# A two-layer cross-attention kernel: a prologue reordered, with layer 1's keys and values made later

## The chip, the cores and the metric

The kernel runs on one core of one Trainium2 chip. Its time is device microseconds for one execution. Lower is better.

## The reference: what is computed

Two cross-attention layers follow each other, for 4 batches of 1024 queries of width 256, with 16 heads of width 16. Both layers attend to the same context of 64 keys per batch.

```python
# layer 0
query, key, value = q @ Wq.T + bq, ctx @ Wk.T + bk, ctx @ Wv.T + bv      # split into 16 heads
attn = softmax(where(mask, -inf, query @ key.T / 4))
x = layer_norm(q + (attn @ value) @ Wo.T + bo) * gamma + beta
# layer 1, queries from x, keys and values from the same context, causal mask
att = softmax(causal(Q @ K.T / 4)) @ V
att = layer_norm(att + x) * ln_g + ln_b
out = gelu(att @ W1.T + b1) @ W2.T + b2 + att
```

## The kernel before, in words

**Tiles and steps.** The 4096 queries are cut into 8 tiles of 512 (two to a batch, channels on the partitions). A four-stage pipeline works on up to four tiles at once: in one `step`, tile `tx` goes through layer 0's attention, `ty` (one tile older) through layer 1's attention, `tv` through the first feed-forward product and `to` through the second. `tn` is the next tile, which is loaded and whose queries are made. `run_steps` (L300) writes out the first three steps, loops over pairs of steps, and writes out the last ones. The first step has `tx` alone (the code calls it `first`); the second has `tx` and `ty`.

**Order.** Each engine has its own written-out instruction stream (L321 SyncE, L451 TensorE, L863 ScalarE, L1078 VectorE, L1321 GpSimd); engines meet only at semaphores, and each runs its stream in order. SyncE issues nearly all transfers, ScalarE a few at the start.

**Precision.** A product in full precision is made of three matmuls: the rounded part times the rounded part, and each rounded part times the other's remainder (`product_half`, L462). So each weight and activation exists as `_hi` and `_lo`. A matmul on plain 32-bit data counts as two instructions in the trace.

**The prologue.** SyncE issues 19 loads in a row (L402 to L419): layer 0's key weights, query weights, x, the mask, value weights, constants, then all other weights, with w1 and w2 (1 MB each) at the end. ScalarE loads the context four times over (L867), because `ctx2` holds each batch's 64 keys twice side by side. TensorE makes layer 0's keys from `ctx2` into `psA` (`keys`, L473), the first of four blocks of values (`context_values`, L481; the value bias is added by a third product with a row of ones, L487), then the queries of tile 0 (`q0`, L538), and a second block of values. ScalarE rounds the keys (`kt_hi`, L879) and VectorE makes their remainder (`kt_lo`, L1093); GpSimd rounds x and makes its remainder (L1325, L1332) and spreads the keys by head (`kb_hi`, L1346).

**What the scores wait for.** Scores are computed twice. The first pass (`scores_max`, L567, from `kb_hi`) only finds each head's maximum, on VectorE (`maximum`, L1170); `turn_max` (L584) transposes the maxima. The second (`scores_pair`, L597) uses queries and keys stacked in `qs` and `ks`. For these SyncE stores `kt_hi` and `kt_lo` to memory in 4 transfers (`store_keys`, L365), waits for them, reads them back in 6 (`stack_keys`, L372), and then copies the queries in 8 transfers for `q_hi` and 4 for `q_lo` (`stack_queries`, L342).

**The first step.** Between the four rounds of `scores_max` TensorE makes the other blocks of layer 0's values, layer 1's keys (`keys_1`, L499) and layer 1's four value blocks (L796 to L803). ScalarE evicts layer 1's keys and both layers' values (L883, L920). After the attention come `folds(0)` (bias products with `wq1` and a centring matrix, L509), `mean_x` (L557), the output projection (`out_proj_half`, L630), `folds(1)` (32 instructions with `w1`), and a wait for `bias_ready` (L839), before the queries of tile 1 (L844). VectorE reaches that bias (`folded_biases(1)`, L1309) after the remainders of `wq1`, `w1` and `w2` (L1307, L1308).

Of the kernel before, what the change touches and what calls it, by code (L numbers as in the profile page):

```python
# [38 lines left out]
P = 128  # L39
# [27 lines left out]
for _n, _w in (("ident", P), ("center", KC * D), ("select", PAIRS * P), ("tile", HC * KEYS),  # L67
               ("head", HC), ("half", 2 * DH), ("causal", KEYS)):
    CCOL[_n] = (at, _w)
    at += _w  # L70
# [8 lines left out]
def constants():  # L79
# [9 lines left out]
    for k in range(KC):  # L89
        part("center")[:, k * D:(k + 1) * D] = np.eye(D)[k * P:(k + 1) * P] - 1.0 / D  # L90
# [48 lines left out]
def build(nc, xT, ctxT, maskT, wqT0, wkT0, wvT0, woT0, wqT1, wkT1, wvT1, w1T, w2T, vecs, bvs, consts, outT):  # L139
    with ExitStack() as ctx:  # L140
# [69 lines left out]
        with ExitStack() as prologue:  # L210
            def raw(name, shape, dt=F32):
                return prologue.enter_context(nc.sbuf_tensor("raw_" + name, [P] + shape, dt))

            raw_wq0, raw_wk0, raw_wv0 = raw("wq0", [KC, D]), raw("wk0", [KC, D]), raw("wv0", [KC, D])
            raw_wo, raw_wq1 = raw("wo", [KC, D]), raw("wq1", [KC, D])
            raw_wk1, raw_wv1 = raw("wk1", [KC, D]), raw("wv1", [KC, D])
            raw_w1, raw_w2 = raw("w1", [KC, FF]), raw("w2", [FG, D])
            ctx2 = raw("ctx", [KC, B, 2, KEYS])
            raw_const = {m: raw(m, [CCOL[m][1]]) for m in ("center", "tile", "select", "causal")}
            bv, one_row = raw("bv", [2 * D])[0:1, :], raw("one_row", [P])[0:1, :]  # L220
            raw_max_rows = res[:].rearrange("p c (q s) -> p (c q) s", s=P)
            kt_lo = [raw(f"kt{l}_lo", [KC, B, KEYS], F32R) for l in range(2)]
        n_hi = [sb(f"n{l}_hi", [P, KC, TOK], F32R) for l in range(2)]
# [14 lines left out]
        res_free = sem("res_free")  # L238
        set_up, ones_set = sem("set_up"), sem("ones_set")
# [56 lines left out]
        KV_COUNT = {"kt0": 1, "v0": 2, "kt1": 3, "v1": 4, "bias0": 5, "bias1": 6}  # L296
# [25 lines left out]
        def _(sp):  # L322
# [83 lines left out]
            load("tile", raw_const["tile"][:], const("tile"))  # L406
            load("head", head[:], const("head"))
            load("half", half[:], const("half"))
            load("wo", raw_wo[:], chunked(woT0))
            load("ident", ident[:], const("ident"))  # L410
            load("wk1", raw_wk1[:], chunked(wkT1))
            load("wv1", raw_wv1[:], chunked(wvT1))
            load("select", raw_const["select"][:], const("select"))
            load("max_rows", raw_max_rows[Q_MAX:Q_MAX + 2, 0, :], const("select")[0:2, 0:P])
            load("center", raw_const["center"][:], const("center"))
            load("wq1", raw_wq1[:], chunked(wqT1))
            load("w1", raw_w1[:], chunked(w1T))
            load("causal", raw_const["causal"][:], const("causal"))
            load("w2", raw_w2[:], chunked(w2T))  # L419

# [3 lines left out]

            def step(tn, tx, ty, tv, to):
# [26 lines left out]
        def _(pe):  # L452
# [20 lines left out]
            def keys(l, raw_w, out):  # L473
                for m in range(KC):
                    for k in range(KC):
                        last = pe.matmul(out[:, m, 0:B * KEYS].rearrange("p (b s) -> p b s", b=B),
                                         raw_w[:, k, m * P:(m + 1) * P], ctx2[:, k, :, 0, :],
                                         start=k == 0, stop=k == KC - 1)
                last.then_inc(kv_ready, 1)

            def context_values(l, raw_w, out, b):  # L481

                dst = out[:, b // 2, (b % 2) * D:(b % 2 + 1) * D]
                for k in range(KC):
                    pe.matmul(dst, ctx2[:, k, b, :, :].rearrange("p j s -> p (j s)"), raw_w[:, k, :],
                              start=k == 0, stop=False)
                last = pe.matmul(dst, one_row, bv[:, l * D:(l + 1) * D], start=False, stop=True)  # L487
                if b == B - 1:
                    last.then_inc(kv_ready, 1)

# [4 lines left out]

            pe.wait_ge(loaded["wk0"], 16)
            pe.wait_ge(loaded["ctx"], 16 * 2 * KC)
            keys(0, raw_wk0, psA)
            def keys_1():  # L499
                pe.wait_ge(loaded["wk1"], 16)  # L500
                pe.wait_ge(v2_ready, 1)
                keys(1, raw_wk1, psF)

            def values_1(b):
                if b == 0:
                    pe.wait_ge(loaded["wv1"], 16)
                context_values(1, raw_wv1, psP, b)

            def folds(part):  # L509

                if part == 0:
                    pe.wait_ge(loaded["vec"], 16)
                    pe.wait_ge(loaded["center"], 16)
                    pe.wait_ge(loaded["wq1"], 16)
                    wait(pe, pr_ready[0], PAIRS)
                    for m in range(KC):
                        fold(psS[:, 0, :], m, raw_wq1, lambda k: col("be0", k), m)
                        fold(psS[:, 0, :], KC + m, raw_const["center"][:].rearrange("p (k o) -> p k o", k=KC), lambda k: col("bo0", k), m)
                        last = fold(psS[:, 0, :], 2 * KC + m, raw_const["center"][:].rearrange("p (k o) -> p k o", k=KC), lambda k: col("be0", k), m)
                else:  # L520
                    pe.wait_ge(loaded["w1"], 16)
                    for g in range(FG):
                        last = fold(psS[:, 1, :], g, raw_w1, lambda k: col("be1", k), g)
                last.then_inc(kv_ready, 1)
# [59 lines left out]
            def turn_max(l, t, tx, ty):  # L584
# [45 lines left out]
            def out_proj_half(t, m, k, ty):  # L630
# [5 lines left out]
                elif k == 0:  # L636
                    wait(pe, q_lo_ready[1], ty.count(KC, m + 1))
                last = product_half(psA[:, m, :], wo_hi[:, k, m * P:(m + 1) * P], wo_lo[:, k, m * P:(m + 1) * P],
# [4 lines left out]
            def attention(l, t, tn, tx, ty, tv, to):  # L643
# [29 lines left out]
                elif l == 0 and ty is None:  # L673
                    pe.wait_ge(v2_ready, 2)
                elif l == 1 and tv is not None:
# [7 lines left out]
                scores_pair(l, t, 7)  # L683
                if woven:
# [86 lines left out]
            def step(tn, tx, ty, tv, to):  # L771
# [4 lines left out]
                first = ty is None  # L776
# [14 lines left out]
                for i in range(SUB):  # L791
# [4 lines left out]
                    if first:  # L796
                        if i == 0:
                            for b in range(2, B):
                                context_values(0, raw_wv0, psF, b)
                        else:  # L800
                            if i == 1:
                                keys_1()
                            values_1(i - 1)  # L803
# [4 lines left out]
                if first:  # L808
                    values_1(B - 1)
                    pe.wait_ge(consts_ready, len(raw_const) - 1)  # L810
                    pe.wait_ge(max_rows_ready, 1)
                turn_max(0, tx, tx, ty)
                if to is not None:
# [7 lines left out]
                for i in range(SUB):  # L821
# [4 lines left out]
                    if i == 0 and first:  # L826
                        folds(0)
# [19 lines left out]
            pe.wait_ge(loaded["wv0"], 16)  # L847
            pe.wait_ge(loaded["bv"], 16)
            pe.wait_ge(set_up, 1)
            context_values(0, raw_wv0, psF, 0)  # L850
            pe.wait_ge(kt_lo_ready, KC)
            for m in range(KC):
                q0(Tile(0, 0), m)
            context_values(0, raw_wv0, psF, 1)
# [9 lines left out]
        def _(act):  # L864

            act.dma_start(vec[:], vecs).then_inc(loaded["vec"], 16)
            for j in range(2):  # L867
                for k in range(KC):
                    act.dma_start(ctx2[:, k, :, j, :], ctxT[k * P:(k + 1) * P, :].rearrange("p (b s) -> p b s", b=B)
                                  ).then_inc(loaded["ctx"], 16)  # L870
            act.dma_start(bv, bvs).then_inc(loaded["bv"], 16)

            act.preload_act_table_set("natural_log_exp_and_others")
            act.wait_ge(loaded["wq0"], 16)
            act.copy(wq0_hi[:], raw_wq0[:]).then_inc(wh_ready, 1)
            act.wait_ge(loaded["vec"], 16)
            act.wait_ge(kv_ready, KV_COUNT["kt0"])
            for m in range(KC):
                act.activation(kt_hi[0][:, m], psA[:, m, 0:B * KEYS].rearrange("p (b s) -> p b s", b=B), ACT.Identity,  # L879
# [572 lines left out]
```

## Time and profile before

| | us |
|---|---|
| median of three runs | 556.31 (555.43 to 558.42) |
| the profiled execution, its own time | 556.26 |
| its span, first to last instruction | 554.4 |
| outside the span | 1.9 |
| TensorE busy | 499.2 (90%) |
| VectorE, ScalarE, GpSimd busy | 331.0, 303.0, 202.1 |

The span runs from the first to the last instruction. The clock that the throttle granted to TensorE averages 0.951 of full speed. The first 74 us are the prologue and the first step; from then on the pipeline fills.

### The profile page before, as it was taken

To read this page: it belongs to the slowest core of one execution; us is meant where nothing else is said; L and a number is where in the kernel's file an instruction comes from. 1 tells how busy PE (TensorE), PEld (TensorE's weight loads), DVE (VectorE), ACT (ScalarE), POOL (GpSimd) and SP (SyncE) were. 2 spreads that over 40 slices of the span, in tenths; PEclk is the share of its full clock that TensorE was granted. 3 is DMA by queue.
4 is the path that set the end of the run, shared out by engine and by line. 5 is a ranking of instruction groups with operands and counts; after the bars stand their busy time and mean duration, and the time that the engine had idled before them with its cause. 6 is when DMAs were issued, how large, how long until landed. Compare 5 with 4: busy or idle time off the path is not lost.

```text
span 554.4 us, 7017 instructions
## 1 busy us (share of the span) xinstructions
PE 499.2 (90%) x2256; PEld 330.1 (60%) x2256; DVE 331.0 (60%) x460; ACT 303.0 (55%) x461; POOL 202.1 (36%) x160
## 2 busy tenths in 40 slices
PE   1997688695899999999999999999999998968997
PEld 1663644352466667766666667676667674515776
DVE  2533754648574877488748774786578655744310
ACT  1226215253588358735883587448844884336680
POOL 5130400034036333661273327611843154003652
PEclk9999688697899999999999999999999998978999
DMA  8770042506040525042504350334033310230011
GB/s 268 232 193 0 1 100 69 128 4 154 1 114 4 116 93 124 8 111 83 114 4 101 104 116 14 90 102 101 15 76 90 90 28 1 61 94 1 0 40 38
DMA packets 38385, 42.70 MB, mean 77 GB/s; under 512 B 17747, under 2 KB 21205, under 8 KB 38358
## 3 DMA queue, kind: packets, MB, share of 16 engines
q1 hardware_dynamic: 36100, 41.82, 29.4%
q10 hardware_dynamic: 2258, 0.54, 0.5%
q8 instruction: 14, 0.23, 0.2%
q14 instruction: 13, 0.11, 0.1%
HBM read 11.67 MB, written 5.24 MB: 31 GB/s over the span
## 4 chain that ended last, share of the span: by engine, by line
PE 78%; DVE 8%; ACT 4%; SPq 3%; DMA 3%; issue 3%; POOL 1%; ACTq 0%; DVEq 0%
PE psP L457 9%; PE psP L458 8%; PE psP L459 8%; PE psS L608 6%; PE psA L464 5%; PE psS L579 5%; PE psA L466 4%; PE psA L465 4%; PE psF L702 4%; PE psF L624 3%; PE psP L624 3%; PE psF L627 3%; PE psS L612 3%; PE psP L627 3%; PE psS L581 2%
## 5 line engine op out<-in xcount | busy, mean ns | idle before, releaser
L1395 POOL TENSOR_TENSOR h_lo<-h_f,h_hi 128x512 fp32r<-128x512 f32 x64 | 86.4, 1363 | 172.9 <-ACT h_hi L933 172.6
L1174 DVE TENSOR_REDUCE mx<-psS 128x8 f32<-128x512 f32 x128 | 82.5, 685 | 24.3 <-PE psS L581 12.6
L952 ACT ACTIVATE probs<-psS 128x512 f32<-128x512 f32 x128 | 69.8, 593 | 40.4 <-PE psS L612 14.5
L579 PE MATMUL psS<-kb_hi,q_hi 128*128 128x512 f32 x128 | 57.6, 484 | 5.5 <-DVE mx L1174 4.4
L608 PE MATMUL psS<-qs,ks 128*128 128x512 f32 x128 | 54.4, 445 | 7.7 <-DMA qs<-nmx 4.9
L457 PE MATMUL psP<-n_hi,w_hi 128*128 128x512 f32 x128 | 52.4, 409 | 0.6 <-DVE n_lo L1214 0.6
L927 ACT ACTIVATE h_f<-psP,b1f 128x512 f32<-128x512 f32 x64 | 43.9, 686 | 12.8 <-PE psP L459 9.0
L458 PE MATMUL psP<-n_lo,w_hi 128*128 128x512 f32 x128 | 50.3, 393 | 0.0
L459 PE MATMUL psP<-n_hi,w_lo 128*128 128x512 f32 x128 | 50.1, 392 | 0.0
L608 PEld LDWEIGHTS psS<-qs,ks 128*128 128x128 f32 x128 | 24.6, 194 | 33.4 <-issue 14.5
L457 PE MATMUL psP<-h_hi,w_hi 128*128 128x512 f32 x96 | 41.8, 436 | 0.0
L933 ACT CAST h_hi<-h_f 128x512 fp32r<-128x512 f32 x64 | 39.8, 621 | 1.8
L579 PEld LDWEIGHTS psS<-kb_hi,q_hi 128*128 128x128 f32 x128 | 25.3, 198 | 23.8 <-DVE mx L1174 12.7
L459 PE MATMUL psP<-h_hi,w_lo 128*128 128x512 f32 x96 | 37.7, 392 | 0.0
L458 PE MATMUL psP<-h_lo,w_hi 128*128 128x512 f32 x96 | 37.6, 392 | 0.0
L1182 DVE TENSOR_TENSOR att<-psP,rinv 128x512 f32<-128x512 f32 x16 | 11.1, 692 | 40.9 <-ACT rinv L968 40.9
L1214 DVE TENSOR_TENSOR n_lo<-n,n_hi 128x1024 fp32r<-128x1024 f32 x16 | 19.5, 1221 | 22.9 <-ACT n_hi L982 22.9
L457 PEld LDWEIGHTS psP<-n_hi,w_hi 128*128 128x128 f32 x128 | 24.2, 189 | 15.0 <-issue 4.3
L1325 POOL TENSOR_SCALAR x_hi<-x_raw 128x1024 fp32r<-128x1024 f32 x8 | 9.2, 1146 | 63.2 <-PE psF L563 44.5
L1382 POOL TENSOR_TENSOR zsum<-h_f 128x512 f32<-128x512 f32 x7 | 14.9, 2123 | 44.7 <-ACT h_f L997 44.7
L581 PE MATMUL psS<-tile_id,nm 128*128 128x512 f32 x72 | 29.7, 412 | 0.0
L612 PE MATMUL psS<-nm,select 128*128 128x512 f32 x64 | 26.5, 413 | 1.2 <-ACT nm L938 1.2
(158 smaller groups left out, 1059.8 us busy)
## 6 DMA issues: line engine op xcount, KB each, us to landing
qs<-q_hi SPq DMA_DIRECT2D x128, 128.0 KB, 2.4
qs<-q_lo SPq DMA_DIRECT2D x64, 128.0 KB, 2.3
x_raw<-in_xT SPq DMA_DIRECT2D x8, 512.0 KB, 4.1
outT<-res SPq DMA_DIRECT2D x16, 256.0 KB, 2.1
raw_w<-in_w1T SPq DMA_DIRECT2D x1, 1024.0 KB, 9.8
raw_w<-in_w2T SPq DMA_DIRECT2D x1, 1024.0 KB, 11.2
ks<-kt_hi_scratch SPq DMA_DIRECT2D x32, 32.0 KB, 1.9
raw_wk<-in_wkT SPq DMA_DIRECT2D x2, 256.0 KB, 4.9
```

The lines of the kernel that those rows point to most:

```text
L457: pe.matmul(out, w_hi[k], a_hi[k], start=start and k == 0, stop=False)
L458: pe.matmul(out, w_hi[k], a_lo[k], start=False, stop=False)
L459: last = pe.matmul(out, w_lo[k], a_hi[k], start=False, stop=stop and k == k_n - 1)
L579: last = pe.matmul(psS[:, c, :], q_hi[l][:, c, tok], kb_hi[l][:, c, :], start=True, stop=not masked)
L581: last = pe.matmul(psS[:, c, :], nm[:, tok], tile_id[:], start=False, stop=True)
L608: last = pe.matmul(out, ks[l][:, p, :], qs[:, p // PPC, p % PPC, :], start=True, stop=l == 1 and t.half > 0)
L612: last = pe.matmul(out, select[:, p, :], nm0[:], start=False, stop=True)
L927: act.activation(h_f[:, g % NHF, :], psP[:, g % 2, :], ACT.Gelu, bias=b1f[:, g:g + 1]).then_inc(h_ready, 1)
L933: act.copy(h_hi[:, g, :], h_f[:, g % NHF, :]).then_inc(h_hi_ready, 1)
L952: act.activation(probs[:, p % NPB, :], psS[:, p % 2, :], ACT.Exp, scale=SCALE).then_inc(pr_ready[l], 1)
L1174: dve.tensor_reduce(mx[l][:, i, c * HC:(c + 1) * HC], psS[:, c, :].rearrange("p (h k) -> p h k", k=KEYS), AXX, ALU.max).then_inc(mx_ready[ ...
L1395: pool.tensor_tensor(h_lo[:, g, :], h_f[:, g % NHF, :], f(h_hi[:, g, :]), ALU.subtract).then_inc(h_lo_ready, 1)
```

## The change

- SyncE loads x and the mask first, then only what layer 0 needs; wv1, wq1, w1, w2, the causal constant and the `max_rows` move behind the first `stack_queries`, ahead of the load of tile 1.
- ScalarE loads the context once (1 KB rows) and `wk0`; GpSimd doubles the context into `ctx2`. The value bias is loaded to all partitions, and VectorE adds it while it evicts the values.
- VectorE makes x's first remainder. GpSimd makes the remainder of `w2`, in the second step.
- TensorE's order: keys, queries of tile 0, one block of values; one block of values after each of the first three rounds of `scores_max`; layer 1's keys in two halves, inside and after the first attention; layer 1's values around the output projection; `folds_1` in the second step, in halves ahead of and behind `turn_max`.
- The centring matrix goes; two products with `ones` take its place.
- VectorE makes the remainders of `wq1` and `w1` in the second step.

```diff
-            load("wk0", raw_wk0[:], chunked(wkT0))
+            load_tile(Tile(0, 0))
             load("wq0", raw_wq0[:], chunked(wqT0))
-            load_tile(Tile(0, 0))
...
             wait_alone(sp, sync_passed, (ks_zeroed, 2))
             store_keys(0)
             stack_keys(0, Tile(0, 0))
+            def late_loads():
+                load("wv1", ...); load("wq1", ...); load("w1", ...); load("w2", ...)
+                load("causal", ...); load("max_rows", ...)
...
                     stack_queries(0, tx, tx)
+                if tx is not None and ty is None:
+                    late_loads()
                 if tn is not None:
                     load_tile(tn)
@@ TensorE
-                    pe.matmul(dst, ctx2[:, k, b, :, :]..., raw_w[:, k, :], start=k == 0, stop=False)
-                last = pe.matmul(dst, one_row, bv[:, l * D:(l + 1) * D], start=False, stop=True)
+                    last = pe.matmul(dst, ctx2[:, k, b, :, :]..., raw_w[:, k, :], start=k == 0, stop=k == KC - 1)
...
                 elif l == 0:
-                    pe.wait_ge(kt_lo_ready, 2 * KC)
+                    pe.wait_ge(kt_lo_ready, KC)
...
                 scores_pair(l, t, 7)
+                if l == 0 and ty is None:
+                    pe.wait_ge(loaded["wk1"], 16)
+                    wait(pe, q_lo_ready[0], KC)
+                    keys(1, raw_wk1, psA, 0)
...
+                if second:
+                    folds_1(0, FG // 2)
                 turn_max(0, tx, tx, ty)
+                if second:
+                    folds_1(FG // 2, FG)
...
                     if i == 0 and first:
-                        folds(0)
+                        keys(1, raw_wk1, psA, 1)
+                        folds_0()
...
                 if first:
+                    for b in range(B // 2):
+                        values_1(b)
                     for m in range(KC):
                         for k in range(KC):
                             out_proj_half(tx, m, k, ty)
-                    folds(1)
-                    pe.wait_ge(bias_ready, 4)
+                    for b in range(B // 2, B):
+                        values_1(b)
+                    pe.wait_ge(bias_ready, 3)
@@ ScalarE
+            act.dma_start(raw_ctx[:], ...); act.dma_start(raw_wk0[:], ...)
-            for j in range(2):
-                for k in range(KC):
-                    act.dma_start(ctx2[:, k, :, j, :], ...)
...
                     queries(1, ty)
+                if first:
+                    act.wait_ge(wo_step, 4)
+                    act.copy(wo_hi[:], raw_wo[:]).then_inc(wh_ready, 1)
                 reciprocals(0, tx, 1, tx)
                 if first:
+                    keys_hi(1, psA)
                     weights_q1()
@@ VectorE
+            dve.wait_ge(x_split, 1)
+            dve.tensor_tensor(x_lo[:], x_raw[:, 0], f(x_hi[:]), ALU.subtract).then_inc(x_split, 1)
...
                     queries_lo(0, tx)
+                if second:
+                    weights_q1_lo()
...
                 maximum(0, tx, 3)
+                if first:
+                    context_values(0)
+                    centred_wo()
-                if ty is not None and tv is None:
+                if second:
                     inverse_deviation(0, ty)
                     normal(0, ty)
+                    folded_biases(1)
+                    weights_lo()
...
                     add_projection(tx)
-                    weights_q1_lo()
-                    weights_lo()
-                    folded_biases(1)
+                    context_values(1)
+                    max_rows()
@@ GpSimd
+            pool.wait_ge(loaded["ctx"], 16)
+            pool.tensor_scalar(ctx2[:]..., raw_ctx[:]....to_broadcast([P, KC * B, 2, KEYS]), 1.0, 0.0, ALU.mult, ALU.add)
...
+                if tx is not None and ty is not None and tv is None:
+                    pool.wait_ge(kt_hi_ready, 2 * KC)
+                    blocks(1, ty)
+                    second_weights()
                 if tn is not None and tv is None:
                     split_x(tn)
```

## Rows read from the trace of the kernel before

**Rows 1.** Windows: busy time (instructions) by engine, granted clock, DMA share, GB/s.

```profile
0.00:12.00 12.00, 0.20 (x1) 0.23 (x2) 3.11 (x8) 1.90 (x2) 7.40 (x8) 1.00 0.88 250
...
22.00:28.00 6.00, 5.93 (x23) 3.72 (x23) 4.76 (x8) 1.01 (x1) 0.42 (x1) 1.00 0.25 57
...
55.50:61.00 5.50, 5.34 (x14) 4.26 (x14) 2.36 (x7) 2.68 (x2) 3.34 (x2) 0.50 0.00 0
61.00:65.00 4.00, 3.67 (x33) 3.58 (x31) 3.85 (x5) 1.06 (x1) 1.94 (x1) 0.93 0.02 4
...
82.00:85.00 3.00, 0.61 (x5) 0.31 (x5) 2.90 (x4) 0.59 (x1) 0.00 (x0) 1.00 0.72 152
85.00:90.00 5.00, 5.00 (x12) 2.70 (x12) 0.11 (x1) 2.87 (x5) 0.00 (x0) 0.66 0.49 146
```

**Rows 2.** The chain that ended last, in order of time: start, length, what.

```profile
3.24 8.42 DMA raw_ctx<-in_ctxT
11.80 3.75 PE psA L476 x8
...
27.64 1.97 PE psF L476 x8
```

**Rows 3.** Timeline, TensorE in the first step: start, length, line, what.

```profile
22.08 0.50 PE L579 MATMUL psS<-kb_hi,q_hi 128*128 128x512 f32 x1
...
37.95 0.60 PE L594 MATMUL psF<-ident,mx 128*16 128x128 f32 x4
...
38.31 0.48 PE L608 MATMUL psS<-qs,ks 128*128 128x512 f32 x1
...
43.36 1.06 PE L624 MATMUL psP<-probs,vb 128*32 128x512 f32 x8
```

**Rows 4.** Timeline of the prologue, GpSimd, VectorE and a block of values.

```profile
9.36 2.34 POOL L1332 TENSOR_TENSOR x_lo<-x_raw,x_hi 128x1024 fp32r<-128x1024 f32 x1
...
16.25 0.88 DVE L1093 SCALAR_TENSOR_TENSOR raw_kt_lo<-psA,vec,kt_hi 128x256 fp32r<-128x256 f32 x2 [8.88 <-ACT kt_hi L879]
16.67 2.04 POOL L1346 TENSOR_TENSOR kb_hi<-kt_hi,head 128x512 fp32r<-128x512 f32 x2 [3.69 <-ACT kt_hi L879]
...
32.06 1.03 PE L485 MATMUL psP<-raw_wv,raw_ctx 128*128 128x256 f32 x4
```

**Rows 5.** DMA issues of the first 13 us: KB each, median us from issue to landing.

```profile
x_raw<-in_xT SPq DMA_DIRECT2D x1, 512.0 KB, 6.1
```

**Rows 6.** Timeline, SyncE's queue in the prologue and the first step.

```profile
24.00 1.78 SPq L381 DMA_DIRECT2D ks<-kt_hi_scratch  x4
...
36.13 1.07 SPq L370 DMA_DIRECT2D kt_hi_scratch<-kt_hi  x2
```

**Rows 7.** The tile kt_lo_scratch, its four stores in the first 60 us.

```profile
DMA to landing us min/median/max: 1.8/3.5/4.6
```

**Rows 8.** Timeline, the second step.

```profile
74.06 1.40 PE L702 MATMUL psF<-sqsum,ones 128*128 128x512 f32 x2
...
75.08 5.10 SPq L353 DMA_DIRECT2D qs<-q_hi  x8
...
80.50 1.31 DVE L1174 TENSOR_REDUCE mx<-psS 128x8 f32<-128x512 f32 x2 [0.21 <-PE psS L581]
...
84.99 0.76 PE L608 MATMUL psS<-qs,ks 128*128 128x512 f32 x1 [1.84 <-DMA qs<-q_lo]
...
90.14 1.06 PE L624 MATMUL psP<-probs,vb 128*32 128x512 f32 x8
```

**Rows 9.** Timeline, the end of the first step.

```profile
55.66 0.77 PE L464 MATMUL psA<-q_hi,wo_hi 128*128 128x512 f32 x1 [1.19 <-issue]
...
60.91 3.76 PE L493 MATMUL psS<-vec,raw_w 128*128 128x1 f32 x32
...
61.76 0.87 DVE L1128 SCALAR_TENSOR_TENSOR wq_lo<-raw_wq,vec,wq_hi 128x256 fp32r<-128x256 f32 x2
...
68.78 0.79 PE L464 MATMUL psA<-x_hi,wq_hi 128*128 128x512 f32 x1 [4.11 <-DVE b1f L1121]
```

More of the change, by code:

```diff
@@ L66 @@
 CCOL, at = {}, 0
-for _n, _w in (("ident", P), ("center", KC * D), ("select", PAIRS * P), ("tile", HC * KEYS),
+for _n, _w in (("ident", P), ("select", PAIRS * P), ("tile", HC * KEYS),
                ("head", HC), ("half", 2 * DH), ("causal", KEYS)):
@@ L423, in _ @@
             stack_keys(0, Tile(0, 0))
+            def late_loads():
+                load("wv1", raw_wv1[:], chunked(wvT1))
+                load("wq1", raw_wq1[:], chunked(wqT1))
+                load("w1", raw_w1[:], chunked(w1T))
+                load("w2", raw_w2[:], chunked(w2T))
+                load("causal", raw_const["causal"][:], const("causal"))
+                load("max_rows", raw_max_rows[Q_MAX:Q_MAX + 2, 0, :], const("select")[0:2, 0:P])
             def step(tn, tx, ty, tv, to):
@@ L469, in chunks, with keys, context_values, values_1 @@
                 return [t[:, k, :] if m is None else t[:, k, m * P:(m + 1) * P] for k in range(KC)]
[L473 to L483, printed above, removed]
-                for k in range(KC):
-                    pe.matmul(dst, ctx2[:, k, b, :, :].rearrange("p j s -> p (j s)"), raw_w[:, k, :],
-                              start=k == 0, stop=False)
-                last = pe.matmul(dst, one_row, bv[:, l * D:(l + 1) * D], start=False, stop=True)
+            def keys(l, raw_w, out, m):
+                for k in range(KC):
+                    last = pe.matmul(out[:, m, 0:B * KEYS], raw_w[:, k, m * P:(m + 1) * P],
+                                     raw_ctx[:, k, :, :].rearrange("p b s -> p (b s)"), start=k == 0, stop=k == KC - 1)
+                if m == KC - 1:
+                    last.then_inc(kv_ready, 1)
+            def context_values(raw_w, b):
+                dst = psP[:, b // 2, (b % 2) * D:(b % 2 + 1) * D]
+                for k in range(KC):
+                    last = pe.matmul(dst, ctx2[:, k, b, :, :].rearrange("p j s -> p (j s)"), raw_w[:, k, :],
+                                     start=k == 0, stop=k == KC - 1)
                 if b == B - 1:
                     last.then_inc(kv_ready, 1)
+            def values_1(b):
+                if b == 0:
+                    pe.wait_ge(loaded["wv1"], 16)
+                    pe.wait_ge(att_ready[0], 1)
+                context_values(raw_wv1, b)
             def fold(out, o, w, v, m):
@@ L494, in fold @@
                 return last
-            pe.wait_ge(loaded["wk0"], 16)
[L497 to L524, printed above, removed]
@@ new lines, in folds_0 @@
+            def folds_0():
+                pe.wait_ge(loaded["wq1"], 16)
+                wait(pe, pr_ready[0], PAIRS)
+                for m in range(KC):
+                    fold(psS[:, 0, :], m, raw_wq1, lambda k: col("be0", k), m)
+                pairs = vec[:, VCOL["bo0"]:VCOL["bo0"] + 4 * KC].rearrange("p (v k) -> p v k", v=2)
+                for k in range(KC):
+                    last = pe.matmul(psS[:, 0, KC:KC + 2], f(ones[:]), pairs[:, :, k], start=k == 0, stop=k == KC - 1)
+                last.then_inc(kv_ready, 1)
@@ new lines, in folds_1 @@
+            def folds_1(g0, g1):
+                if g0 == 0:
+                    pe.wait_ge(loaded["w1"], 16)
+                    pe.wait_ge(v2_ready, 2)
+                for g in range(g0, g1):
+                    last = fold(psP[:, 1, :], g, raw_w1, lambda k: col("be1", k), g)
+                if g1 == FG:
+                    last.then_inc(kv_ready, 1)
+            pe.wait_ge(loaded["wk0"], 16)
+            pe.wait_ge(loaded["ctx"], 16)
+            for m in range(KC):
+                keys(0, raw_wk0, psF, m)
@@ L673, in attention @@
                 elif l == 0 and ty is None:
+                    pe.wait_ge(v2_ready, 1)
+                elif l == 0 and tv is None:
                     pe.wait_ge(v2_ready, 2)
+                    pe.wait_ge(bias_ready, 4)
                 elif l == 1 and tv is not None:
@@ L775, in step @@
                 most, quarter = FG - 3, FG // SUB
-                first = ty is None
+                first, second = ty is None, ty is not None and tv is None
                 if to is not None:
@@ L795, in step @@
                     scores_max(0, tx, i)
[L796 to L803, printed above, removed]
+                    if first and i < SUB - 1:
+                        context_values(raw_wv0, 1 + i)
                     if to is not None and i < SUB - 1:
@@ L1024, in step @@
                     return
-                if first:
-                    keys_values_1()
                 neg_max_0(tx)
@@ L1071, in step @@
                     queries(0, tn, range(1, KC))
-                if first:
-                    act.wait_ge(bias_ready, 5)
             run_steps(act, step)
@@ new lines, in wo_low, with max_rows @@
+            def wo_low():
+                dve.wait_ge(wh_ready, W_ORDER["wo"])
+                dve.wait_ge(wo_step, 4)
+                dve.tensor_tensor(wo_lo[:], raw_wo[:], f(wo_hi[:]), ALU.subtract).then_inc(wl_ready, 1)
+            def max_rows():
+                dve.wait_ge(loaded["max_rows"], 16)
+                dve.wait_ge(ks_zeroed, 2)
+                dve.tensor_copy(ks[1][Q_MAX:Q_MAX + 2], raw_max_rows[Q_MAX:Q_MAX + 2, 0:1, :].to_broadcast([2, PAIRS, P])).then_inc(max_rows_ready, 1)
@@ L1255, in step @@
             def step(tn, tx, ty, tv, to):
-                first = tx is not None and ty is None
+                first, second = tx is not None and ty is None, tx is not None and ty is not None and tv is None
                 if tx is None:
@@ L1267, in step @@
                 maximum(0, tx, 1)
-                if first:
-                    key_lo(1, psF)
                 if tv is not None:
@@ L1290, in step @@
                 normalise(0, tx, (0,))
+                if first:
+                    wo_low()
                 if ty is not None:
@@ L1293, in step @@
                 normalise(0, tx, (1,))
+                if first:
+                    key_lo(1, psA)
                 for i in range(SUB):
```

139 lines of the change are left out of this document (65 added, 74 removed).

## The prediction

> **What bounds the kernel now.** The table has TensorE busy for 90% of the span, but the change touches only the first 90 us, so the reading is by stretch. I read the windows first [rows 1]: nearly nothing runs on TensorE in the first 12 us, while the loads move 250 GB/s; later there are stretches in which the granted clock is 0.50, that is 1.2 instead of 2.4 GHz. Then the chain that ended last [rows 2]: its first links are the context's transfer, 8.42 us up to 11.66, and behind it layer 0's keys, eight instructions in 3.75 us. From the third step on it is TensorE's own products, which the change leaves alone. So what it gains at the end of the second step's attention should reach the end of the kernel unchanged. The sum goes in three parts: the start of the first attention (A), the end of the first step (C), the second step (D).
>
> **A: the first attention's start.** Now TensorE begins the first scores at 22.08, the maxima are turned at 37.95, and the first pair starts at 38.31 [rows 3]. Those 15.9 us hold layer 1's keys, its four value blocks, three blocks of layer 0 and the bias products; the change leaves four rounds of scores and three blocks of values there, each round about as long as two blocks of 1.03 us [rows 4], some 8 us in all. So what is late next is SyncE's chain, not TensorE.
> I follow that chain. The first loads are now x (0.5 MB), the context once (0.25 MB) and wk0 (0.25 MB): 1.05 MB. At the 250 GB/s of [rows 1], start included, that is 4.2 us; x now takes 6.1 us from issue to landing [rows 5], and issued first it would land by 7. I take 6.3, nearer to the row that is a landing; the ends are 4.2 and 7. Then keys as now, 3.75 us: 10.05. From there to the end of `kt_lo` is now 17.13 - 15.55 = 1.58 us [rows 2, 4]: 11.6. VectorE has wq0's and x's remainders done by then, because x's rounding follows x's landing.
> Four stores at 1.07 us for two [rows 6] end at 13.75, the last one issued at 13.2. A store lands 1.8 us after its issue where nothing is ahead of it, and 4.6 at most, in the prologue [rows 7]. By 13 us SyncE's 2.5 MB and ScalarE's 0.8 MB are through at 250 GB/s, so only little is ahead: 2.5 us, landed at 15.7. Now they land just before 24.00, behind w1 and w2. Six readbacks at 1.78 us for four [rows 6] take 2.7: 18.4. The twelve query copies and their landing are taken whole from the second step, where the pair waits for them: 84.99 - 75.08 = 9.9 us [rows 8]. The first pair starts at 28.4. The queries' products (done some 4 us after the keys) and `kb_hi`, 2.04 us [rows 4], are ready by 15, and the rounds of scores end near 22.5.
> From the first pair to the first values it now is 43.36 - 38.31 = 5.05 us [rows 3]. Now TensorE idles from 22.5 to 28.4. In the second step it idles for most of 82 to 85, the clock falls, and that stretch takes 90.14 - 84.99 = 5.15 us [rows 1, 8]; I take that. A = 38.31 - 28.4 - 0.1 = **9.8 us**. Ends: 7.0 (landing at 7, stores 4.6) and 13.5 (landing at 4.2, stores 1.8, a clock that stays high, about 0.9 more).
> Of the clock: The granted clock of 0 to 12 us reads 1.00 [rows 1], yet the first eight key instructions take 3.75 us and the same eight at 27.64 take 1.97 [rows 2]. The Trainium skill ("TensorE: Matmul & The Clock Gate", What's actually happening) says that the throttled state is the default and that activity releases it. By the record A would be 1.8 us larger; by the page, as by the durations, it stays 9.8.
>
> **Edits at nothing.** In A, the value bias on VectorE, the centring of `wo` and `wo_low` lie in VectorE's idle time between the last maximum (22.5) and the first normalisation; without that cover they cost about 4 us. Doubling the context on GpSimd has no row; it lies between nothing and x's remainder, 2.34 us [rows 4], and only the values need it, which are ready 5 us ahead. `wo_hi` and `keys_hi(1)` on ScalarE lie where it waits for the values and the normalisation; the first half of layer 1's keys (1 us) where TensorE waits for the last exponentials, the second with the shorter folds in the place of the old folds; `key_lo(1)` where VectorE waits for `att_hi`. SyncE issues six late loads behind the copies, ahead of tile 1's x: about 3 us of issues and 2.5 MB. At 250 GB/s x is there near 40; it is wanted at 44.7; each microsecond later costs one. GpSimd's remainder of `w2`, twice the 2.34 us, is needed two steps later, and layer 1's blocks (2.0 us) behind the second step's attention. The wait for layer 1's key remainders stands in front of the output projection, behind values that take longer.
>
> **C: the first step's end.** Times are those of the trace before, less A. `mean_x` ends 1.19 us before 55.66, at 54.47; then come two blocks of layer 1's values, the output projection (12 matmuls), two more blocks, and at once tile 1's queries (12 matmuls). What goes: the 32 folding instructions from 60.91 and the wait for VectorE, which ends at 68.78 [rows 9]. At the low clock two blocks cost what the keys cost, 3.75 us, and a matmul (60.91 - 55.66)/12 = 0.44; at the high one 2.06 [rows 4] and 0.23 (the ratio of the two key rows). The level now is 0.50 until 61 [rows 1], and I keep that: values to 58.2, six matmuls to 60.8, six fast ones to 62.2, values to 64.2, queries to 67.0. Now the second step begins at 74.06 [rows 8]: C = **7.1 us**. All fast: 54.47 + 2.06 + 2.8 + 2.06 + 2.8 = 64.2, so 9.9. All slow: 54.47 + 3.75 + 5.25 + 3.75 + 5.25 = 72.5, so 1.6.
>
> **D: the second step.** `weights_q1_lo` (0.87 us [rows 9]) stands ahead of the first maximum, so the last one ends at 82.7 instead of 80.50 + 1.31 = 81.8 and TensorE's last scores move by as much, to 81.9. The folds are 32 instructions in 3.76 us; half of them run to 83.8, the transposes to 84.3, the other half to 86.2. The pair now starts at 84.99, because of the copies [rows 8]: D = **-1.2 us**. The new wait for `bias_ready` holds TensorE's values and, behind them, pairs 6 and 7 and ScalarE's exponentials; VectorE has the bias near 86.5, and the values come at 91. The remainder of `w1` then ends before `n_hi` is there. Ends: 0 (a clock that the folds keep high) and -3.1 (the second half at twice the time).
>
> **Sum.** 9.8 + 7.1 - 1.2 = 15.7 us off the profiled execution's 556.26, which stands 0.05 under the median: **540.5 us**.
>
> **Rivals.**
> 1. *The clock stays low* from TensorE's wait for the copies to tile 1's queries: C is 1.6, the time 546. For it: 0.50 over 55.5 to 61; the new stretch ahead is idler. Against: now the level is high again at 61 to 65 although only folds run. Chance 0.15. The Trainium skill ("TensorE: Matmul & The Clock Gate", HAM oscillation) tells of waits for transfers that drop the clock time after time; that would be this rival.
> 2. *The clock stays high*, since values fill the gap in front of the projection: 2.8 us more in C and 0.9 in A, 537. For it: no idle microsecond is left there. Against: the level now falls before that gap. Chance 0.14.
> 3. *The prologue's transfers stay late*: x and wk0 land at 7 and the stores meet the loads (4.6): A 7.0, 543. Chance 0.08.
> 4. *The work only moves*: if TensorE's own work bounded the first step, the gain would be only its wait for VectorE at 68.78, 4.1 us [rows 9]: 552. Against it stand the idle first 12 us [rows 1]. Chance 0.04.
> 5. *Slower: the late loads.* wv1, wq1, w1, w2 and tile 1's x, 3.0 MB in all, now follow the copies, from 28.5 on. At the 57 GB/s of 22 to 28 us [rows 1] x would land 53 us later, at 81; the first step wants it when `mean_x` is done, at 54.47 - 9.8 = 44.7. That loses 36.3 us against the 15.7 won: 577. It decides where x lands after 44.7 + 15.7 = 60.4, that is below 94 GB/s. Against: in that window little was queued, and full queues moved 250. Chance 0.03.
>
> **How the numbers follow.** The forecast itself, from 538 to 543, gets 0.53; the rivals have 0.44, and 0.03 is left for no change. Two in ten left out go to rival 4, rival 5, no change and the ends of the sum beyond A = 13 or D = -3: the range is 533.5 to 547.5. A measurement of this kernel tells 0.5%, 2.8 us, from no change. Faster by more: 0.94; within: 0.03; slower: 0.03.
>
> **What would show it.** Right: keys near 6.3; stores landed by 16; the first pair at 28.4, released by the copies of `q_lo`; tile 1's queries straight behind the values, ending 16.9 us earlier than now; the second step's pair released by the folds, 11.2 us after the last query is rounded. Wrong: a first pair after 32, `x_hi` of tile 1 waiting for its load, or a granted clock of 0.50 through all of the projection and the queries.

## The result, and the profile after

The changed kernel takes 539.22 us (median of four, 537.92 to 543.34) against 555.87: ratio 0.9694, interval 0.9644 to 0.9744. The profiled execution is the longest of its four, 543.34 us with a span of 541.5, so its marks are compared with 556.26 and 554.4.

The timeline of the changed kernel, first up to the first step's end; columns as in [rows 3] (POOL is GpSimd, DVE VectorE, ACT ScalarE, SPq SyncE's queue; in brackets stands the idle time before and what ended it):

```profile
6.97 3.78 PE L474 MATMUL psF<-raw_ctx,raw_wk 128*128 128x256 f32 x8 [6.97 <-DMA raw_wk<-in_wkT]
...
8.59 0.62 ACT L882 CAST wq_hi<-raw_wq 128x512 fp32r<-128x512 f32 x1 [5.02 <-DMA raw_wq<-in_wqT]
...
10.30 1.62 DVE L1089 TENSOR_TENSOR x_lo<-x_raw,x_hi 128x1024 fp32r<-128x1024 f32 x1
11.85 0.86 DVE L1093 SCALAR_TENSOR_TENSOR raw_kt_lo<-psF,vec,kt_hi 128x256 fp32r<-128x256 f32 x2
...
12.80 0.94 SPq L368 DMA_DIRECT2D kt_hi_scratch<-kt_hi  x2
...
16.69 1.77 SPq L379 DMA_DIRECT2D ks<-kt_hi_scratch  x4
...
25.45 0.60 PE L593 MATMUL psF<-ident,mx 128*16 128x128 f32 x4 [0.96 <-issue]
...
29.27 0.49 PE L607 MATMUL psS<-qs,ks 128*128 128x512 f32 x1 [3.22 <-DMA qs<-q_lo]
...
34.11 1.06 PE L623 MATMUL psP<-probs,vb 128*32 128x512 f32 x8
...
44.02 0.79 PE L562 MATMUL psF<-x_hi,ones 128*128 128x512 f32 x1 [1.34 <-DVE att L1195]
...
45.89 2.39 PE L483 MATMUL psP<-raw_wv,raw_ctx 128*128 128x256 f32 x8
...
46.27 1.04 POOL L1342 TENSOR_SCALAR x_hi<-x_raw 128x1024 fp32r<-128x1024 f32 x1 [6.59 <-PE psF L562]
...
50.87 1.89 PE L483 MATMUL psP<-raw_wv,raw_ctx 128*128 128x256 f32 x8
...
52.40 0.58 PE L463 MATMUL psA<-x_hi,wq_hi 128*128 128x512 f32 x1
```

The second step of the same kernel:

```profile
55.33 1.02 PE L711 MATMUL psF<-sqsum,ones 128*128 128x512 f32 x2
...
56.91 1.64 DVE L1139 SCALAR_TENSOR_TENSOR wq_lo<-raw_wq,vec,wq_hi 128x256 fp32r<-128x256 f32 x2
...
64.31 1.84 PE L496 MATMUL psP<-vec,raw_w 128*128 128x1 f32 x16
...
66.46 2.57 PE L496 MATMUL psP<-vec,raw_w 128*128 128x1 f32 x16
...
68.90 0.77 PE L607 MATMUL psS<-qs,ks 128*128 128x512 f32 x1
...
74.50 1.07 PE L623 MATMUL psP<-probs,vb 128*32 128x512 f32 x8
```

The reader sees the keys at 6.97 instead of 11.80 [rows 2], the readback at 16.69 instead of 24.00 [rows 6], and a first pair that now waits 3.22 us for the copies of `q_lo`, with the maxima long turned. The first values come at 34.11 instead of 43.36 [rows 3]: A = 9.25. The second step begins at 55.33 instead of 74.06 [rows 8]: 18.73 less, so C = 9.48. Its first values come at 74.50 instead of 90.14, 15.64 less: D = -3.09. GpSimd's rounding of tile 1's x waits for `mean_x`, not for a load.

Behind that point part of it is given back. A mark that each step has once is ScalarE's rounding of layer 0's attention (`att_hi`, `q_hi<-att` in the trace): its first three are at 53.25, 102.10 and 161.18 before and 44.00, 86.80 and 149.67 after. The stretch from the second to the third takes 59.1 us before and 62.9 after, 3.8 us more, though the change touches nothing in it. It holds the end of the second step and the beginning of the third, and is called the third step's stretch below. From the third to the eighth mark both take 280.2 us within 0.1, at full clock. Windows of the stretch from first to second and from second to third mark; the columns are those of [rows 1]. Before:

```profile
53.25:102.10 48.85, 36.62 (x146) 22.88 (x146) 27.88 (x39) 18.37 (x25) 7.59 (x4) 0.79 0.24 57
102.10:161.18 59.08, 48.43 (x194) 27.06 (x195) 39.23 (x54) 27.77 (x44) 13.44 (x10) 0.83 0.32 77
```

After:

```profile
44.00:86.80 42.80, 37.82 (x162) 25.08 (x162) 28.74 (x42) 18.39 (x25) 13.19 (x8) 0.85 0.33 77
86.80:149.67 62.87, 51.59 (x194) 28.84 (x195) 39.30 (x54) 27.86 (x43) 13.41 (x10) 0.78 0.29 68
```

The second row of each has 194 matmuls; TensorE is busy 51.59 instead of 48.43 us for them and the granted clock is 0.78 instead of 0.83, while VectorE, ScalarE and GpSimd work as long as before. The theory: waits set the gain up to the second step, and behind it only the clock's level differs.

### The profile page after: what moved, and what is told of

It is laid out like the page before. It is cut to its first block, busy times and chain, and to the rows that moved or that the text cites. A ratio compares the mean times of both kernels' runs of the same rounds, so it can differ in the third digit from the quotient of the medians.

```text
span 541.5 us, 6964 instructions
## 1 busy us (share of the span) xinstructions
PE 493.3 (91%) x2228; PEld 328.8 (61%) x2228; DVE 332.6 (61%) x461; ACT 301.3 (56%) x459; POOL 204.9 (38%) x161
## 4 chain that ended last, share of the span: by engine, by line
PE 77%; DVE 8%; ACT 5%; SPq 4%; DMA 3%; issue 2%; POOL 0%; DVEq 0%; ACTq 0%
PE psP L456 9%; PE psP L457 8%; PE psP L458 8%; PE psS L607 7%; PE psS L578 5%; PE psA L463 4%; PE psA L465 4%; PE psA L464 4%; PE psF L711 4%; PE psF L623 3%; PE psS L611 3%; PE psP L623 3%; PE psF L626 3%; PE psP L626 3%; PE psS L580 2%
## 5 line engine op out<-in xcount | busy, mean ns | idle before, releaser
L1183 DVE TENSOR_REDUCE mx<-psS 128x8 f32<-128x512 f32 x128 | 82.6, 684 | 22.9 <-PE psS L580 11.6
L578 PE MATMUL psS<-kb_hi,q_hi 128*128 128x512 f32 x128 | 57.4, 479 | 8.5 <-DVE mx L1183 7.0
L607 PE MATMUL psS<-qs,ks 128*128 128x512 f32 x128 | 57.5, 470 | 8.3 <-DMA qs<-nmx 4.6
L607 PEld LDWEIGHTS psS<-qs,ks 128*128 128x128 f32 x128 | 26.2, 206 | 34.1 <-issue 13.6
L1414 POOL TENSOR_TENSOR zsum<-h_f 128x512 f32<-128x512 f32 x7 | 14.9, 2126 | 44.7 <-ACT h_f L996 44.7
L611 PE MATMUL psS<-nm,select 128*128 128x512 f32 x64 | 28.0, 438 | 0.2 <-ACT nm L937 0.2
L458 PEld LDWEIGHTS psP<-n_hi,w_lo 128*128 128x128 f32 x128 | 24.0, 188 | 5.3
```

The costliest lines, as they stand in the source:

```text
L458: last = pe.matmul(out, w_lo[k], a_hi[k], start=False, stop=stop and k == k_n - 1)
L578: last = pe.matmul(psS[:, c, :], q_hi[l][:, c, tok], kb_hi[l][:, c, :], start=True, stop=not masked)
L607: last = pe.matmul(out, ks[l][:, p, :], qs[:, p // PPC, p % PPC, :], start=True, stop=l == 1 and t.half > 0)
L611: last = pe.matmul(out, select[:, p, :], nm0[:], start=False, stop=True)
L1183: dve.tensor_reduce(mx[l][:, i, c * HC:(c + 1) * HC], psS[:, c, :].rearrange("p (h k) -> p h k", k=KEYS), AXX, ALU.max).then_inc(mx_ready[ ...
```

## The experiments

Marks are first instructions of a kind; ratios are to the kernel before.

**The changed kernel again.**

> The changed kernel, unaltered, once more. Theory (the early gain is set by waits, and only the clock's level differs from execution to execution): the marks up to the second step's first values agree with the first look within 1.5 us (first pair 29.3, tile 1's queries done 55.3, second step's pair 68.9), while marks behind it differ by up to 4 us, with a granted clock of 0.50 at other places; time 537 to 544. Rival (the 3.8 us lost between the second step's end and 150 us are a wait that the change made): the loss stands again, within 0.5 us, at the same instructions.

539.05 us, ratio 0.9701 (0.9635 to 0.9768). First pair 28.60, queries done 56.14, second step's pair 69.40: within 0.8 us of the first execution. The third step's stretch:

```profile
87.42:145.23 57.81, 46.21 (x194) 25.59 (x195) 39.06 (x54) 27.75 (x43) 13.45 (x10) 0.88 0.32 77
```

57.8 us at a clock of 0.88, against 62.9 at 0.78, with the same program. The rival falls: the loss is not a wait that the change makes each time. How often an execution falls into either case is not shown.

**The late loads early again.**

```diff
-            def late_loads():
+            load("wv1", ...); load("wq1", ...); load("w1", ...); load("w2", ...)
+            load("causal", ...); load("max_rows", ...)
             wait_alone(sp, sync_passed, (ks_zeroed, 2))
             store_keys(0)
```

> The six late loads go back ahead of the key stores. Theory (SyncE's chain sets the first attention, and the stores stood behind w1 and w2): the stores land at 22 to 23 us instead of 16.6, the first pair comes at 34 to 35.5 instead of 29.3, the time is 5 to 6 us longer than the changed kernel's. Rival (TensorE's own order made the gain, the loads' place does nothing): first pair at 29 to 30, the same time.

546.36 us, ratio 0.9830 (0.9782 to 0.9877). SyncE's queue and the pair:

```profile
21.75 1.77 SPq L379 DMA_DIRECT2D ks<-kt_hi_scratch  x4
...
22.79 0.60 PE L589 MATMUL psF<-ident,mx 128*16 128x128 f32 x4 [0.96 <-issue]
...
34.27 0.79 PE L603 MATMUL psS<-qs,ks 128*128 128x512 f32 x1 [10.88 <-DMA qs<-q_lo]
```

The maxima are turned at 22.79, and TensorE waits 10.88 us for the copies. The loads' place is worth 5.0 to 5.7 us of A. The time is 7 us longer than the changed kernel's, more than the expected 5 to 6; the third step's stretch of this execution takes 60.8 us.

**ScalarE issues ten of SyncE's transfers.**

```diff
-            stack_keys(0, Tile(0, 0))                       # SyncE
...
+            act.wait_ge(kt_stored[0], 16 * 2 * KC)          # ScalarE, behind queries(0, Tile(0, 0))
+            act.dma_start(f(ks[0][...]), table[...]).then_inc(ks_loaded[0], 16)     # six
...
+            act.wait_ge(q_lo_ready[0], KC)
+            act.dma_start(f(qs[Q_LO:...]), f(q_lo[0][...])).then_inc(stacked[0], 16)  # four
```

> ScalarE issues the six readbacks of the keys and the four copies of the queries' remainder in the first step, beside SyncE's eight copies. Theory (the number of issues on one queue is what the first pair waits for): the first pair moves from 29.3 to 26.5 to 27, where the transposed maxima are the next bound; the time is 2 to 3 us shorter. Rival (the transfers themselves or the keys' way through memory take the time, not the issues): first pair at 28.8 to 29.3, no difference.

```profile
16.64 1.78 ACTq L927 DMA_DIRECT2D ks<-kt_hi_scratch  x4
...
17.35 5.48 SPq L351 DMA_DIRECT2D qs<-q_hi  x8
...
19.55 2.97 ACTq L931 DMA_DIRECT2D qs<-q_lo  x4
...
27.09 0.50 PE L608 MATMUL psS<-qs,ks 128*128 128x512 f32 x1 [1.46 <-DMA qs<-q_hi]
```

The pair moves from 28.6 or 29.3 to 27.09, and the clock stays at 1.00 up to the first mark: first values at 31.09 instead of 34.1 to 34.4. The issues on one queue are what it waited for, and it still waits 1.46 us for SyncE's eight. The time, 540.25 us, ratio 0.9736 (0.9704 to 0.9767), shows none of that: the third step's stretch takes 60.8 us. The expected 2 to 3 us missed.

**The folds spread over the rounds, wq1's remainder behind the maxima.**

```diff
+                    if second:
+                        folds_1(*((0, 2), (2, 3), (3, 4), (4, FG))[i])     # behind scores_max(0, tx, i)
...
-                    folds_1(0, FG // 2)                                    # ahead of turn_max
...
-                    folds_1(FG // 2, FG)                                   # behind turn_max
...
-                    weights_q1_lo()                                        # ahead of the first maximum
...
+                    weights_q1_lo()                                        # ahead of weights_lo
```

> The folds of the second step go between its four rounds of scores, and the remainder of wq1 behind the maxima. Theory (folds and that remainder, not the copies, hold the second step's first pair, 13.4 us behind the rounding of tile 1's queries against 10.7 before): the pair comes 10.7 to 11.2 us behind it, about 2.5 us earlier, and the time is 1.5 to 3 us shorter. Rival (the copies hold it, as they did before the change, and the low clock makes the rest): the pair moves by less than 0.7 us.

```profile
66.45 0.79 PE L607 MATMUL psS<-qs,ks 128*128 128x512 f32 x1 [1.07 <-DMA qs<-q_lo]
```

The second step's pair comes 10.5 us behind its queries (66.45 against 55.93) instead of 13.3 to 13.6, the first values 3.0 us nearer. The folds and that remainder, which were moved together here, held it; now the copies release it. The time stays: 539.38 us, ratio 0.9695 (0.9665 to 0.9724), with 59.0 us in the third step's stretch; that part of the expectation missed.

**The folds back at the first step's end** (`folds_1(0, FG)` into `psS` behind the last values, its bias behind `max_rows`).

> The folds with w1 return to the end of the first step, ahead of tile 1's queries, with their bias behind them on VectorE; w1's and w2's remainders stay in the second step. Theory (in the change the folds were taken off one path, 3.8 us, and put on another, where they cost 2 to 3): tile 1's queries end 3.5 to 4 us later behind mean_x than in the repeat (11.6), the second step's pair comes 10.7 to 11.8 us behind them instead of 13.3, so that the time is 1 to 2 us longer than the changed kernel's, within what clocks scatter. Rival (the gain of the first step's end is the folds' place itself): 3.8 us longer in all, nothing given back.

Queries done 16.46 us after `mean_x` (43.57 to 60.03) instead of 11.65: 4.8 us later, more than foreseen: the folds take 3.5 us, and the queries behind them 4.2 instead of 2.9, more than half of them at the low level. The pair comes 12.0 us behind them instead of 13.3, so 1.3 is given back. 544.58 us, ratio 0.9784 (0.9725 to 0.9843). Neither expectation holds in size; by these marks the move itself is worth some 3.5 us.

**The kernel before, with only w1, w2, wq1 and the centring matrix loaded later.**

> The kernel before with one edit: the centring matrix, wq1, w1 and w2 are loaded behind the first copies of the queries instead of ahead of the key stores. Theory (in the kernel before, TensorE's own row of scores, keys and values sets the first attention, and SyncE's chain alone stood only a microsecond behind it): readback at 18 to 21 instead of 24.0, but the first pair still at 37.5 to 38.5 and the time within 1 us of before. Rival (the loads' place carries the gain by itself): first pair at 33 to 35, time 3 to 5 us shorter.

```profile
20.80 1.78 SPq L381 DMA_DIRECT2D ks<-kt_hi_scratch  x4
...
37.29 0.60 PE L595 MATMUL psF<-ident,mx 128*16 128x128 f32 x4
37.65 0.48 PE L609 MATMUL psS<-qs,ks 128*128 128x512 f32 x1
```

Readback at 20.80, and the first pair at 37.65 without a wait behind the turned maxima; 556.50 us, ratio 1.0011 (0.998 to 1.0043). Alone, the loads' place is worth nothing: TensorE's own row, with layer 1's keys and values in it, ends the wait. A needed both edits.

**The edits of the third and fourth together, w2's remainder on VectorE.**

> ScalarE's issues of the third experiment, the spread folds of the fourth, and w2's remainder on VectorE instead of GpSimd. Theory (the gains up to the second step add): first pair at 27, second step's pair at 61 to 62 (69.4 in the repeat), second normalisation cast at 79 to 80.5 (87.4); time 533 to 537, less what the clock takes back. Rival (the third step waits for something that no earlier work moves): the cast of the third step stays at 143 to 145 and the time at 538 to 540.

The second mark is at 83.25 (87.42 in the repeat), less early than expected, and the third at 146.33: the stretch between them takes 63.1 us at a clock of 0.78.

```profile
83.25:146.33 63.08, 51.44 (x194) 28.79 (x195) 39.30 (x54) 27.87 (x44) 13.43 (x10) 0.78 0.30 71
```

538.30 us, ratio 0.9705 (0.9658 to 0.9752). In this execution what was won early was taken back in the third step's stretch.

**Idle matmuls in TensorE's waits.** They leave results that nothing reads.

```diff
+            def idle(out, n):
+                for _ in range(n):
+                    pe.matmul(out, wq0_hi[:, 0, 0:P], x_hi[:, 0, :], start=True, stop=True)
...
+                if first: idle(psF[:, 1, :], 8)                            # behind turn_max(0, ...)
+                    if second: idle(psP[:, 0, :], (10, 3, 3, 3)[i])        # behind scores_max(1, ty, i)
+                if third: idle(psP[:, 0, :], 12)                           # ahead of the statistics, 4 per round
```

> The changed kernel with idle matmuls that nothing reads: 8 of 512 columns in TensorE's wait for the copies of the first step, 19 between the second step's rounds of layer 1's scores, 24 at the third step's start. Theory (from the first attention to the third step the clock's level sets part of the length): the time at the low clock between the first and the third cast of the attention, 27 to 40 us in two looks, falls under 15, that stretch shrinks from 101 to 106 us to 92 to 98, the time to 530 to 535. Rival (the level is low only where other engines are waited for, so it costs nothing): same length within 1 us, or longer by the fillers' own time.

538.13 us, ratio 0.9698 (0.9659 to 0.9738): the expectation missed. From the first to the third mark it takes 101.3 us, against 100.8 in the repeat and 105.7 in the first execution, so the rival, by which a higher level gains nothing, still stands here. The third step's stretch:

```profile
86.37:144.84 58.47, 50.49 (x229) 30.69 (x228) 38.95 (x54) 27.87 (x44) 14.04 (x10) 0.97 0.32 77
```

A clock of 0.97 and yet 58.5 us: the level is high nearly throughout, but the one spell that is left falls on dense work. Timeline of the same kernel:

```profile
94.42 0.47 PE L463 MATMUL psA<-q_hi,wo_hi 128*128 128x512 f32 x1 [1.19 <-DVE q_lo L1335]
...
97.11 0.47 PE L611 MATMUL psS<-qs,ks 128*128 128x512 f32 x1 [1.76 <-DMA qs<-nmx]
...
97.76 0.39 PE L464 MATMUL psA<-q_lo,wo_hi 128*128 128x512 f32 x1
...
98.48 0.78 PE L463 MATMUL psA<-q_hi,wo_hi 128*128 128x512 f32 x1
...
99.06 0.63 PE L464 MATMUL psA<-q_lo,wo_hi 128*128 128x512 f32 x1
```

Some 1.4 us behind waits of 1.19 and 1.76 us the projection's matmuls go from 0.39 to 0.63 us. That it is not the sum of the low time that counts, but what runs in it, is only argued so far; the last two experiments fill the wait of 1.76 us.

**The context four times again**, ahead of wk0 on ScalarE's queue.

> The context is loaded four times again, 256-byte rows on ScalarE's queue ahead of wk0, and GpSimd doubles nothing; all else as changed. Theory (the first link of the gain is the lighter context load): keys start at 10.5 to 12 instead of 6.7 to 7.0, the stores are issued 3.5 to 4.5 us later, the first pair comes at 32 to 34 and the time is 3 to 5 us longer than the changed kernel's 539. Rival (with the loads' order changed the keys would have come early anyway): keys at 7 to 8, first pair at 28.5 to 30, the same time.

```profile
12.81 3.78 PE L474 MATMUL psF<-raw_ctx,raw_wk 128*128 128x256 f32 x8 [12.81 <-DMA raw_wk<-in_wkT]
```

Keys at 12.81, released by wk0 behind the small rows, first pair at 34.68, 547.62 us, ratio 0.9815 (0.9780 to 0.9850): the first link is worth 5.4 to 6 us of A. All three come later than expected; the time is 8.4 us above the changed kernel's, with 62.9 us in the third step's stretch.

**The seventh experiment with idle matmuls in the other waits too** (also behind the second step's maxima, ahead of `mean_x`, and six between the projection's first product and the first pair of layer 1 in the second step, where the wait of 1.76 us was; the moving operand is the constant `tile_id`).

> The edits of the seventh experiment, with idle matmuls also in the waits that were left: before and after the maxima of the first two steps, in front of mean_x, and between the projection's first product and the second step's pair; they multiply a constant that nothing overwrites. Theory (the dense stretches right behind a wait run at the low clock, and which of them do is a matter of the execution): the time at the low clock between the first and third cast falls under 8 us, the stretch from 40.4 + 63.1 in the seventh to 93 to 98, the time to 530 to 534. Rival (the fillers cost as much as the clock gives): 537 to 540.

```profile
41.36:79.51 38.15, 36.84 (x179) 25.99 (x179) 29.20 (x43) 18.20 (x26) 9.22 (x7) 0.96 0.35 84
79.51:136.92 57.41, 50.37 (x235) 30.54 (x234) 39.06 (x54) 27.79 (x44) 14.23 (x10) 1.00 0.34 80
```

530.29 us (530.21 to 533.76), ratio 0.9543 (0.9516 to 0.9571): 9 us under the changed kernel, the quickest version of the study. The two stretches take 38.2 + 57.4 = 95.6 us instead of the 103.5 of the seventh experiment.

**The same idle matmuls without those other edits.**

> The changed kernel with the idle matmuls of the tenth experiment (8 in the first step's wait, the rest in the same places, none behind the second step's maxima), without its other edits. Theory (ScalarE's issues and the spread folds are worth some 4 us, once the clock no longer takes them back): 533.5 to 536. Rival (the fillers make all of the tenth's gain): 530 to 532. Other rival (they work only where the other edits have shortened the waits): 537 to 540.

536.09 us, ratio 0.9641 (0.9611 to 0.9672), just above the theory's 533.5 to 536. The third step's stretch:

```profile
85.46:142.37 56.91, 50.38 (x235) 30.53 (x233) 38.95 (x54) 27.76 (x43) 14.07 (x10) 1.00 0.33 80
```

In this stretch it differs from the eighth experiment by the six idle matmuls in that wait (and by what the idle ones multiply), and 1.6 us are won. An estimate from the clocks of the windows: the eighth's 3.5 us at the low level cost these 1.6 us, and the repeat's 14 us at the low level cost 0.9 against the same 56.9. So what runs in the low time does count for more than its sum.

By the medians the fillers alone are worth some 3 us, but the intervals of the ratios overlap with the changed kernel's. The other edits are worth 5.8 us beside them, clear of the intervals, where without fillers they brought 1 us at most. (The tenth experiment also has seven idle matmuls behind the second step's maxima, where the eleventh has folds.) The scatter is smaller too: the eight executions of the changed kernel lie between 536.24 and 543.54 us, the four here between 535.10 and 536.98.

## Why the prediction was right, and where a step missed

The forecast was 540.5 us, and 539.22 were measured. Up to the second step's first values 15.7 us were forecast and 15.64 measured. That close an agreement is luck: A came out 0.55 us smaller, C 2.4 us larger, and D took 1.9 us more.

**A** (9.8 forecast, 9.25 measured) held, and by its mechanism: SyncE's chain, released by the copies of `q_lo`. The chain began later than worked out: wk0 landed at 6.97 instead of 6.3, and `kt_lo` was done at 12.71 instead of 11.6. What held `kt_lo` in the end was VectorE, which had waited for wq0 (rounded from 8.59 on) and made x's remainder first, up to 11.92; the forecast had both remainders done by then. From there to the pair each link took what it was given. From the pair to the first values it took 4.84 us here and 5.81 in the repeat, where all matmuls of that stretch ran at the low level, not 5.15. The second and ninth experiments put 5 to 6 us each on the late loads and the lighter context (not to be added: undoing either holds the chain up), and the sixth shows that TensorE's shorter row was needed as well.

**C** (7.1 forecast, 9.5 measured) held in mechanism; the term mis-sized is the clock. Values ran in 2.39 us in front of the projection (3.75 forecast) and in 1.89 behind it, and the projection all at the high level, near the "all fast" end of 9.9; `mean_x`, at the low level, cost 0.7 us of it. The rival in which the clock stays high came closest here, though the clock was at 0.50 from 44 to 46 us and rose ahead of the projection.

**D** (-1.2 forecast, -3.1 measured) held in sign and releaser, at the far end of its range. Three terms were off: wq1's remainder took 1.64 instead of 0.87 us with GpSimd making layer 1's blocks beside it, the second half of the folds 2.57 instead of 1.88, and the pair's way to the values 5.60 instead of 5.15. The second step's pair came 13.6 us behind its queries, not 11.2. The fourth experiment takes the first two away and brings the 10.5 us that the copies need.

**The step that failed** is the sentence that the gain at the second step's end reaches the end unchanged. Of 15.64 us, 11.5 were left at the third mark and 12.9 at the end of that execution; the repeat, with the same program, had 14.9 us at the second step's first values, 16.0 at the third mark and 15.8 at the end. The third step's stretch took 57.8, 59.0, 60.8, 62.9 and 63.1 us in kernels without fillers that have the same instructions in it, with the clock at 0.88, 0.83, 0.83, 0.78 and 0.78; with fillers and a clock of 1.00 it took 56.9 and 57.4. So the level of the clock, which the prediction left out behind the second step, decides how much of the gain arrives. That the total fits as well as it does rests in part on such differences cancelling.

The rival of a clock that stays low and that of the work that only moves did not occur. Of the late transfers wk0 did land at 7, but the `kt_lo` stores landed within 2.3 us and not 4.6. The late loads (the slower rival) were in time: the causal constant released GpSimd at 39.44, and tile 1's x landed near 42 and was waited for by nobody, since `mean_x` ended at 45.9. The Trainium skill ("TensorE: Matmul & The Clock Gate", What's actually happening) has activity release the throttle; the first keys again took 3.78 us at a recorded 1.00 against 1.97 [rows 2], so the durations and not the record tell the level there.

## What to carry to other kernels

Before a wait is shortened, name the next one with its own chain of issues: here the later loads were worth nothing in the kernel before, and 5 us once TensorE's row was shorter and the keys came earlier. In a stretch where TensorE waits often, read its matmuls' durations, not only its busy share: a gain ahead of it can be taken back by the clock, and a median of a few executions hides which. Idle matmuls in those waits are a cheap way to find out, and may pay: 8 us here beside the other edits (538.30 to 530.29).

## What the runs showed of the hardware that was not expected

Which waits are left idle decides which dense work runs at 1.2 GHz: with fillers in most of them the mean granted clock of the third step's stretch rose from 0.88 to 0.97 and nothing was won, because a wait of 1.76 us was left in the projection, and 1.4 us behind it matmuls went from 0.39 to 0.63 us; with that one filled as well, the clock was 1.00 and the stretch 56.9 to 57.4 us. VectorE's two instructions for wq1's remainder took 1.64 us beside GpSimd's blocks, 0.87 without them [rows 9], and 0.88 in the fourth experiment, where GpSimd stood still beside them. At the start of the program the record of the clock does not show the level: it reads 1.00 from 12 to 16 us in the changed kernel, while the matmuls of the first queries are 0.63 us long, against 0.39 from 16.6 us on.
